# Row 0 of a two-layer graph kernel in two strips, with column 0 worked in halves

**Profile.** One profiled execution on the slowest core, in us unless ns is written; L12 is line 12 of the kernel. 1 busy time (PEld: TensorE's weight loads), 2 busy tenths in 40 slices (PEclk: granted clock), 3 DMA queues, 4 the chain that ended last, 5 costly groups with the idle time before them and its releaser, 6 DMA issues.

```text
span 936.8 us, 10384 instructions
## 1 busy us (share of the span) xinstructions
PE 898.4 (96%) x4400; PEld 423.6 (45%) x4400; DVE 242.0 (26%) x591; ACT 71.4 (8%) x173; POOL 53.6 (6%) x101
## 2 busy tenths in 40 slices
PE   4789999999999999999999999999999999999994
PEld 1123333343335555455544455444555445556661
DVE  2210012243033131313040121301300303006787
ACT  2111120000000000000000000000000001004332
POOL 1000000000000000000000000000000000001223
PEclk9899999999999999999999999999999999999997
DMA  9999999999999999999999999989989987889991
GB/s 362 421 422 420 422 420 421 420 422 421 417 420 411 392 364 391 370 420 389 358 402 361 423 375 377 367 317 424 359 327 418 396 303 262 312 307 400 421 397 46
DMA packets 50193, 353.08 MB, mean 377 GB/s; under 512 B 5858, under 2 KB 5858, under 8 KB 7906
## 3 DMA queue, kind: packets, MB, share of 16 engines
q1 hardware_dynamic: 48816, 350.51, 93.5%
q10 hardware_dynamic: 1330, 1.90, 0.6%
HBM read 350.29 MB, written 2.10 MB: 376 GB/s over the span
## 4 chain that ended last, share of the span: by engine, by line
PE 90%; DMA 5%; DVE 2%; SPq 1%; ACT 1%; issue 0%; DVEq 0%; ACTq 0%
PE psum L851 40%; PE psum L862 23%; PE psum L906 19%; PE psum L920 4%; PE psum L922 4%; DMA adj_slots<-in_adj 3%; DMA adj_slots<-in_u 2%; PE psum L959 1%; SPq L310 1%; SPq L299 0%; DVE stat L700 0%; DVE feats L727 0%; DVE stat L722 0%; PE psum L876 0%; DVE closing_operands L664 0%
## 5 line engine op out<-in xcount | busy, mean ns | idle before, releaser
L851 PE MATMUL psum<-adj_slots,feats 128*64 128x512 f32 x1888 | 611.4, 599 | 23.2 <-DMA adj_slots<-in_adj 12.2
L906 PE MATMUL psum<-adj_slots,feats 128*64 128x512 f32 x800 | 348.6, 592 | 0.0
L851 PEld LDWEIGHTS psum<-adj_slots,feats 128*64 128x64 f32 x1888 | 213.3, 138 | 262.2 <-issue 233.2
L862 PE MATMUL psum<-adj_slots,feats 128*64 128x512 f32 x1088 | 267.8, 592 | 0.0
L862 PEld LDWEIGHTS psum<-adj_slots,feats 128*64 128x64 f32 x1088 | 128.6, 137 | 98.6 <-issue 76.9
L906 PEld LDWEIGHTS psum<-adj_slots,feats 128*64 128x64 f32 x800 | 100.9, 136 | 87.6 <-issue 87.6
L599 DVE TENSOR_TENSOR agg<-psum,agg 128x512 f32<-128x512 f32 (+1 forms) x50 | 34.5, 691 | 377.9 <-PE psum L862 270.8
L920 PE MATMUL psum<-adj_slots,feats 128*64 128x512 f32 x160 | 72.1, 593 | 0.7 <-DVE feats L581 0.7
L922 PE MATMUL psum<-adj_slots,feats 128*64 128x512 f32 x160 | 72.2, 594 | 0.0
L334 POOL TENSOR_TENSOR adj_slots<-adj_slots,ident 128x128 f32<-128x128 f32 x64 | 27.1, 454 | 787.5 <-PE psum L851 787.5
L440 ACT COPY agg<-psum 64x512 f32<-64x512 f32 x13 | 7.5, 579 | 550.9 <-PE psum L851 446.8
(11 more groups left out here) (77 smaller groups left out, 225.0 us busy)
## 6 DMA issues: line engine op xcount, KB each, us to landing
adj_slots<-in_adj SPq DMA_DIRECT2D x330, 1024.0 KB, 10.8
adj_slots<-in_x SPq DMA_DIRECT2D x4, 512.0 KB, 14.5
adj_slots<-in_u SPq DMA_DIRECT2D x4, 512.0 KB, 15.3
out<-agg ACTq DMA_DIRECT2D x7, 256.0 KB, 6.0
out<-agg SPq DMA_DIRECT2D x1, 256.0 KB, 2.0
w_both<-in_w ACTq DMA_DIRECT2D x2, 16.0 KB, 7.3
w_lead<-in_w ACTq DMA_DIRECT2D x2, 16.0 KB, 8.7
w_both<-in_b ACTq DMA_DIRECT2D x1, 0.2 KB
```

The source lines that it names most:

```text
L851: yield nc.tensor.matmul(UP[k % 2][h * D:(h + 1) * D, :], feats[:, v.j * TPB + t, 0:D], blk[:, t, :], start=not seen[h], stop=not todo[h])
L862: yield nc.tensor.matmul(bank[h * D:(h + 1) * D, :], feats[:, v.j * TPB + t, D:2 * D], blk[:, t, :], start=not seen[h], stop=last and t == ...
L906: done = nc.tensor.matmul(LOW[k % 2], feats[:, v.j * TPB + t, D:2 * D], adj_slots[:, v.slot, t, :], start=not lows, stop=lows == lows_todo ...
```

**Old kernel.**

| | before |
|---|---|
| median of 3 runs | 938.57 us |
| profiled execution | 938.61 us |
| its span | 936.8 us |
| TensorE matmuls busy | 898.4 us (96%) |
| VectorE / ScalarE / GpSimd busy | 242.0 / 71.4 / 53.6 us |
| mean granted TensorE clock | 0.991 |
| DMA | 353.08 MB, mean 377 GB/s |

**Computes.**

```python
# x, u: (8192, 64); adj: (8192, 8192); W: (128, 64); b: (64,)
x_drop = x * (u >= 0.1) / 0.9
x1 = layernorm(x + adj @ x_drop)                 # layer 1
deg = max(adj.sum(axis=1) + 1, 1)
h = (adj @ x1 + x1) / deg                        # layer 2
z = concat([x1, h], axis=1) @ W + b
out = relu(z)
y = layernorm(x1 + out / max(norm(out), 1e-12))
```

**Patch.** Row 0 is loaded and multiplied in two strips of 256 nodes ("S", halves of every block, 512 KB in pieces of 1 KB). Each strip is turned and normalised by itself. The first two tiles of the 12 early blocks of column 0 ("A", 512 KB each) follow x1 of the first strip, ten of them mixed with the second strip and two behind it; the other two tiles ("B") are loaded and worked in step 1, three of them in step 2. These half blocks go to two PSUM banks by turns. Steps 2 and 3 work 11 and 6 coming rows ahead (before: 8 in step 2, none in step 3), and x and u are loaded earlier between the blocks.

```diff
-HEAD = {1: 1, 2: 4}
-EARLY_ROWS = {1: 12, 2: 8}
+HEAD = {1: 0, 2: 2, 3: 4}
+FILL = 4
+LATE = 2
+BACK = 3
+EARLY_ROWS = {1: 12, 2: 11, 3: 6}
 STAGE = 4
 SHORT = 1
 W_STEP = 4
 TURNED_BY_DVE = range(2, NB - 1)
 TURN_AHEAD = 4
-XU_AFTER = (2, 4, 6)
+XU_AFTER = (1, 3, 5)
+STRIP = BLK // 2
+HALF = TPB // 2
...
-        return [("U", j) for j in range(NB)]
+        strips = [[("S", j, part) for j in range(NB)] for part in range(2)]
+        fore = [("A", i, 0) for i in early_rows(1)]
+        return strips[0] + strips[1][:FILL] + mix(fore[:-LATE], strips[1][FILL:]) + fore[-LATE:]
     kept = keep_in_sbuf()
     wide = [("U", j) for j in range(k, NB) if (k, j) not in kept]
     band = [("U", j) for j in range(k, NB) if (k, j) in kept]
     low = [("L", j) for j in range(k - 1) if k not in early_rows(j + 1)]
     early = [("E", i, k - 1) for i in early_rows(k)]
+    aft = [("B", i, 0) for i in early_rows(1)]
+    if k == 1:
+        early = aft[:len(aft) - BACK]
...
-        return free[:HEAD[k]] + mix(early, free[HEAD[k]:] + hot[:1] + cold + hot[1:] + spread(band, [("L", k - 1)]))
+        return mix(free[:HEAD[k]], aft[len(aft) - BACK:] if k == 2 else []) + mix(early, free[HEAD[k]:] + hot[:1] + cold + hot[1:] + spread(band, [("L", k - 1)]))
...
+def part_of(ev):
+    return "strip%d" % ev[2] if ev[0] == "S" else {"A": "fore", "B": "aft"}.get(ev[0], "all")
...
+            elif part == "strip1":
+                loads.append((b[0], b[1], held[b], used_by[b], part))
+                loads_in[held[b]] += 1
...
-        AHEAD_OUT = psum[:, 7, :]
+        AHEAD_OUT = [psum[:, 7, :], COL[1]]
+        STRIPS = [psum[:, n, 0:STRIP] for n in range(2)]
...
-                sp.dma_start(adj_slots[:, slot], adj[i, j]).then_inc(slot_loaded[slot], 16)
+                tiles = {"fore": slice(0, HALF), "aft": slice(HALF, TPB)}.get(part, slice(0, TPB))
+                nodes = {"strip0": slice(0, STRIP), "strip1": slice(STRIP, BLK)}.get(part, slice(0, BLK))
+                sp.dma_start(adj_slots[:, slot, tiles, nodes],
+                             adj[i, j][:, tiles, nodes]).then_inc(slot_loaded[slot], 16)
...
-                if i not in begun:
-                    begun.add(i)
-                    act.wait_ge(block_used, ahead_end[flushed[0]])
-                    nc.scalar.copy(up_ahead[i], AHEAD_OUT[up, :]).then_inc(ahead_out, 1)
-                    nc.scalar.copy(agg2[low, i // 2, :], AHEAD_OUT[low, :]).then_inc(ahead_out, 1)
-                flushed[0] += 1
+                bank = AHEAD_OUT[kept_ahead[0] % 2]
+                act.wait_ge(block_used, ahead_end[kept_ahead[0]])
+                nc.scalar.copy(up_ahead[i], bank[up, :]).then_inc(ahead_kept, 1)
+                nc.scalar.copy(agg2[low, i // 2, :], bank[low, :]).then_inc(ahead_kept, 1)
+                kept_ahead[0] += 1
...
+                if k == 0:
+                    act.wait_ge(block_used, strip_end)
+                    nc.scalar.copy(agg1[:, 0:STRIP], STRIPS[0]).then_inc(strip_out, 1)
+                    act.wait_ge(strip_var, 1)
+                    nc.scalar.activation(stat[:, 3, 0:HALF], stat[:, 2, 0:HALF], ACT.Sqrt).then_inc(strip_std, 1)
+                    for ev in events[0][:-LATE]:
+                        if ev[0] == "A":
+                            keep_ahead(ev[1])
+                    act.wait_ge(block_used, step_end[0])
+                    nc.scalar.copy(agg1[:, STRIP:BLK], STRIPS[1]).then_inc(up_out, 2)
+                    act.wait_ge(ln_var, 1)
+                    nc.scalar.activation(stat[:, 3, HALF:TPB], stat[:, 2, HALF:TPB], ACT.Sqrt).then_inc(ln_std, 1)
+                    for ev in events[0][-LATE:]:
                         keep_ahead(ev[1])
+                    continue
...
+            def norm_strip(part):
+                here = slice(part * HALF, (part + 1) * HALF)
+                h = work[:, here, :]
+                agg = NAT[:, part * HALF * D:(part + 1) * HALF * D].rearrange("p (t d) -> p t d", d=D)
+                if part == 0:
+                    dve.wait_ge(xd_ready, 2 * CHUNKS)
+                    dve.wait_ge(strip_turned, 1)
+                else:
+                    dve.wait_ge(strip_x1, 1)
+                    dve.wait_ge(nat_done, 1)
+                read, var, std, x1 = [(strip_read, strip_var, strip_std, strip_x1),
+                                      (nat_read, ln_var, ln_std, x1_ready)][part]
+                nc.vector.tensor_tensor(h[:, :, 1:D], agg[:, :, 1:D], feats[:, here, D + 1:2 * D],
+                                        ALU.add).then_inc(read, 1)
+                nc.vector.tensor_scalar(deg[:, here], agg[:, :, 0], 1.0, 1.0, ALU.add, ALU.max).then_inc(read, 1)
+                dve.wait_ge(read, 2)
...
+                dve.wait_ge(std, 1)
+                then(nc.vector.reciprocal(stat[:, 5, here], stat[:, 3, here]))
+                then(nc.vector.tensor_tensor(lead[:, here], h[:, :, 0], stat[:, 5, here], ALU.mult))
+                nc.vector.tensor_tensor(feats[:, here, D + 1:2 * D], h[:, :, 1:D],
+                                        stat[:, 5, here].unsqueeze(2).to_broadcast([P, HALF, D - 1]),
+                                        ALU.mult).then_inc(x1, 1)
...
+                n = kept_ahead + added[0]
+                bank = AHEAD_OUT[n % 2 if n < 2 * kept_ahead else 0]
+                dve.wait_ge(block_used, ahead_end[n])
+                dve.wait_ge(ahead_kept, 2 * kept_ahead)
+                if added[0]:
+                    dve.wait_ge(ahead_added, 2 * added[0])
+                nc.vector.tensor_tensor(up_ahead[i], bank[up, :], up_ahead[i], ALU.add).then_inc(ahead_added, 1)
+                nc.vector.tensor_tensor(agg2[low, i // 2, :], bank[low, :], agg2[low, i // 2, :],
+                                        ALU.add).then_inc(ahead_added, 1)
+                added[0] += 1
...
-            mask(0)
-            for k in range(NB):
+            for c in range(CHUNKS):
+                mask(c)
+            for part in range(2):
+                norm_strip(part)
+            for k in range(1, NB):
...
+            def strip(v, part):
+                blk = arrived(v)
+                if v.j == 0:
+                    pe.wait_ge(ones_made, 1)
+                if v.j % (NB // CHUNKS) == 0:
+                    pe.wait_ge(xd_ready, 2 * (v.j // (NB // CHUNKS)) + 2)
+                for t in range(TPB):
+                    h = t % 2
+                    done = nc.tensor.matmul(STRIPS[part][h * D:(h + 1) * D, :], feats[:, v.j * TPB + t, 0:D],
+                                            blk[:, t, part * STRIP:(part + 1) * STRIP],
+                                            start=v.j == 0 and t < 2, stop=v.j == NB - 1 and t >= TPB - 2)
+                done.then_inc(block_used, 1)
+            def turn_strip(part):
+                if part == 0:
+                    pe.wait_ge(strip_out, 1)
+                    pe.wait_ge(consts_made, 1)
+                else:
+                    pe.wait_ge(up_out, 2)
+                for c in range(part * HALF, (part + 1) * HALF):
+                    for h in range(2):
+                        nodes = slice(c * P + h * D, c * P + (h + 1) * D)
+                        done = nc.tensor.matmul(NAT[h * D:(h + 1) * D, c * D:(c + 1) * D], agg1[:, nodes],
+                                                ident_two[:, :], start=True, stop=True)
+                done.then_inc(strip_turned if part == 0 else nat_done, 1)
+            kept_ahead = sum(ev[0] == "A" for ev in events[0])
+            begun_with = [None, None]
+            def bank_read(n):
+                if n is None:
+                    return
+                if n < kept_ahead:
+                    pe.wait_ge(ahead_kept, 2 * (n + 1))
+                else:
+                    pe.wait_ge(ahead_added, 2 * (n + 1 - kept_ahead))
+            def ahead_event(v, tiles, inside=None):
+                n = ahead[0]
+                b = n % 2 if n < 2 * kept_ahead else 0
+                blk = arrived(v)
+                bank_read(begun_with[b])
+                bank = AHEAD_OUT[b]
+                low = low_half(v.i)
+                for t in tiles:
+                    nc.tensor.matmul(bank[(1 - low) * D:(2 - low) * D, :], feats[:, v.j * TPB + t, 0:D],
+                                     blk[:, t, :], start=t == tiles[0], stop=t == tiles[-1])
+                    done = nc.tensor.matmul(bank[low * D:(low + 1) * D, :], feats[:, v.j * TPB + t, D:2 * D],
+                                            blk[:, t, :], start=t == tiles[0], stop=t == tiles[-1])
+                    if inside is not None and t == tiles[0]:
+                        turn_strip(inside)
+                done.then_inc(block_used, 1)
+                begun_with[b] = n
+                ahead[0] += 1
...
+            strips_done = events[0].index(("S", NB - 1, 1)) + 1
+            for e, ev in enumerate(events[0]):
+                v = next(use)
+                if ev[0] == "S":
+                    strip(v, ev[2])
```

(92 more changed lines are left out.)

**Effect.** Slower: a run takes 0.59% more time than it did.

The changed kernel takes 944.14 us (median of 4 runs, 943.91 to 944.24) against 938.47 us: ratio 1.0059, 95% interval 1.0047 to 1.0071. It is 5.7 us slower. Matmuls are busy for 901.5 us, DMA moves 353.11 MB where it was 353.08, but in 66515 packets instead of 50193.

The account below looks back on a forecast made before the run. The prediction took transfers to bind the kernel up to the first second-layer matmul and TensorE after it. 9 us won less about 4 gave 5 us faster, 933.5 us, range 928.5 to 940.5 us.

Parts of the forecast that it names:

- about 4 us given back in row 1: Sum of the forecast: of the 9 us won before layer 2, about 4 are lost again, leaving 5 us faster.
- Transfers bind the kernel up to the first matmul of layer 2.: Start of the kernel: bound by transfers up to the first second-layer matmul, and by TensorE after it.
- 1 KB pieces cost 8%.: Strip transfers: 1 KB pieces cost 8%, an estimate, moving the landing of some 49 MB from about 119 to 122 us.
- Layer 2 starts near 41 us, 9 us fewer are lost.: Before layer 2: x1 of the first 256 nodes stands near 41 us, 24 us lost, 9 us fewer.
- The transfers were counted from 3 us: Start of the kernel: transfers run at 422 GB/s, 7.1 MB in the first 20 us, as if begun near 3 us.
- the 33 us lost before: Kernel before, up to column 0 at 62.85 us: about 29.5 us of TensorE work, so some 33 us lost.
- The mix gives as much TensorE work as transfers bring.: From 41 us: 10 half blocks of 1.72 us to 12 strips of 0.86 us, TensorE work equal to transfers.
- To the end of step 1, 2 to 5 us go back to transfers.: To the end of step 1: transfers take until 119 or 122 us, TensorE could finish by 119; 2 to 5 us lost.
- Nine more rows give room at the narrow place of step 4.: Step 4, 1.3 us without matmuls behind a transfer: nine more whole blocks drawn forward give about 8 us of room.
- The way to slower that the forecast named: Strips: 1 KB pieces at about 320 GB/s, 12 us more for 16.8 MB, 942 us; slower by over 0.2%: chance 0.14.

**Why the prediction was wrong.**

The forecast was 933.5 us, 5 us faster, with 928.5 to 940.5 us as the range; the kernel takes 944.14 us, 5.7 us slower. The main cause is that the strips are moved in pieces of 1 KB, in a part of the kernel that its transfers bind up to 110 us, well past row 0. With pieces of 4 KB and the same matmuls it took 939.84 us, 4.3 us less; and the kernel before, with nothing changed but row 0 in 1 KB pieces, took 947.36 us, against 939.90 us with as many transfers in 4 KB pieces. What is left with 4 KB pieces, 1.2 us more than before and no gain, is bound by transfers too: with 2.9 MB fewer to move before row 1 that kernel took 933.21 us, while 4.3 us less TensorE work there gave only 0.7 us.

The steps of the forecast are held here against a ledger, in which "lost" is the time up to an instruction less TensorE's work up to it at full clock. The forecast had 9 us won at the start of layer 2, nothing lost while strips and half blocks of column 0 are mixed, and about 4 us given back in row 1. Measured were 1.2 us won, 2.8 us lost in the mix, 4.8 us in row 1, and 0.7 us won back by 260 us.

- "Transfers bind the kernel up to the first matmul of layer 2." Held for the kernel before, where TensorE has no idle time between 80 and 120 us. In the changed one they bind on: TensorE waits for a transfer at 87.86 and still at 110.37 us.
- "1 KB pieces cost 8%." This is the term that failed. Half a block took 1.5 us, with 4 KB pieces 1.27 us, and in the kernel before the rate fell from 422 to 349 GB/s, by 17%. Over 16.8 MB that is some 8 us where 3 were given; the run with 1 KB pieces alone measured 7.5 us beyond the same kernel in 4 KB pieces. The Trainium skill, in DMA: Bandwidth & Descriptors, section "Why small descriptors are slow (HBM only)", tells of a fixed overhead of about three bus cycles per packet, with 32 bytes in a cycle; for 1 KB that would be, as an estimate, 3 in 32 or 9%. The direction agrees with the trace, but the 53 ns of a 1 KB packet, 41 ns by bytes, are 29% more.
- "Layer 2 starts near 41 us, 9 us fewer are lost." It started at 48.77 us, and 30.7 us were lost instead of 31.9: 1.2 us fewer. Four things were off. The pieces took 4.2 us (it starts at 44.59 us with 4 KB). The transfers were counted from 3 us, but a block lands later than the bytes sum up to: before, the last block of row 0 had landed at 55.25 us, when 21.0 MB were needed and, by the rates of its windows, 21.9 MB moved. The first half block of column 0 stands behind five strips of the second strip in the order of the transfers, so x1, known after 46.2 us, was no longer what it waited for. And the 33 us lost before were 1 us too many: the trace shows two blocks of row 1 ahead of column 0, sixteen instructions at 58.45 us, not one.
- "The mix gives as much TensorE work as transfers bring." 2.8 us were lost in it (30.7 to 33.5). The work was counted rightly, 0.86 us for a strip and 1.72 us for a half block, 2.58 us for the two; but their transfers take 2.75 us with 1 KB pieces, and at first they came every 2.74 to 2.79 us. Longer pieces alone did not cure it: with 4 KB the mix lost 2.9 us. With the 2.9 MB fewer it lost 0.5 us.
- "To the end of step 1, 2 to 5 us go back to transfers." 4.8 us did (33.5 to 38.3), so this size was right, but there was no lead of 9 us to pay it from. Row 1 has ten blocks of 1 MB with 1.72 us of work each, and only half blocks between them. Before, blocks with 3.43 us of work per 1 MB stood there, and TensorE had them to work on while transfers went ahead.
- "Nine more rows give room at the narrow place of step 4." Right: without them the kernel took 948.19 us, 4.1 us more. But the kernel before lost only 1.3 us there, so there was little to win.
- The way to slower that the forecast named, 1 KB pieces at about 320 GB/s, is the one that came true, at 349 GB/s. Its chance was put too low for a term that no row of the trace bore on.

What is left over: with 4 KB pieces the kernel is still 1.2 us slower than before. By 80 us it has moved 30.8 MB (20 us at each of 326, 409, 397 and 410 GB/s) where the kernel before has moved 32.3 MB, 3.4 us of transfer behind. How much of that is due to waits for free slots, to the count of transfers and to the start was not taken apart, and with it the cause of the 2.9 us lost in its mix stays open.

**What to carry to other kernels.**

A finer split of a transfer-bound stage pays only if the split keeps the pieces long: lay the operand out so that a half is one contiguous run per partition. Where two resources take turns as the bound, keep a ledger of both: work drawn forward into one gap leaves the next stage with fewer TensorE microseconds per loaded megabyte, and TensorE time won there comes back as waiting. Remove bytes and remove work in separate runs; the one that moves the end names the bound. Take the cost of an instruction from the start of one to the start of the next: the length that the timeline lists for a group ends later than the next group can begin.

**What the runs showed of the hardware.**

With row 0 of the kernel before loaded in pieces of 1 KB, 349 GB/s were moved from 40 to 60 us, at a DMA share of 1.10; with the same transfers in pieces of 4 KB it was 414 GB/s, and with whole blocks in pieces of 8 KB 422 GB/s. From 40 to 50 us, when all three still wait for blocks of row 0, it was 348, 410 and 420 GB/s.

A matmul instruction with 256 float32 columns costs half of one with 512 columns, 0.107 us. Eight are listed with 1.06 us, but where neither transfers nor weights are late the next matmul starts 0.86 us after the first of them: at 46.64 us behind 45.78 us in the run with 2.9 MB fewer, and at 47.19 us behind 46.33 us in the one with only the pieces of the strips made 4 KB long. A block of eight with 512 columns is listed with 1.92 us in the same way and costs 1.717 us. The weight loads beside the strips have a mean of 148 ns in the changed kernel and 155 ns with 4 KB pieces, longer than the step of 107 ns between two matmuls, and did not hold them up there:

```profile
L932 PEld LDWEIGHTS psum<-adj_slots,feats 128*64 128x64 f32 x256 | 19.4, 148 | 41.9 <-DMA adj_slots<-in_adj 23.2
```

```profile
L944 PEld LDWEIGHTS psum<-adj_slots,feats 128*64 128x64 f32 x256 | 20.2, 155 | 37.3 <-issue 17.5
```
